# One step's order of a fused attention and expert kernel, written out as a table of words

**Profiler page.** How to read it: one execution, slowest core, us unless ns; L and a number is a source line. 1 busy time by engine, 2 the same in 40 slices (tenths; PEclk the granted TensorE clock), 3 DMA queues, 4 the chain that set the end, 5 groups by cost and what they waited for, 6 DMA issues and landing times.

```text
span 1639.5 us, 18712 instructions
## 1 busy us (share of the span) xinstructions
PE 1362.3 (83%) x6844; PEld 786.6 (48%) x6844; DVE 1279.8 (78%) x1305; ACT 1063.9 (65%) x1855; POOL 973.1 (59%) x746
## 2 busy tenths in 40 slices
PE   5513678799888988899888988899888997999598
PEld 3313545455455445555465445555464545554343
DVE  3999989997979886996979886996969997970000
ACT  3534464767667766767667766777667865775476
POOL 3583556566559547666559547666566647344544
PEclk7767799899999999899999999899999998999899
DMA  5200000000001000000001000000001000100000
GB/s 182 77 0 26 0 27 1 1 27 13 1 1 65 13 1 1 32 33 14 1 1 63 16 1 1 24 16 13 1 1 39 13 1 1 39 13 1 0 14 26
DMA packets 14251, 32.75 MB, mean 20 GB/s; under 512 B 2384, under 2 KB 5328, under 8 KB 13904
## 3 DMA queue, kind: packets, MB, share of 16 engines
q1 hardware_dynamic: 14160, 31.56, 5.4%
HBM read 23.17 MB, written 8.39 MB: 19 GB/s over the span
## 4 chain that ended last, share of the span: by engine, by line
PE 46%; DVE 20%; ACT 17%; POOL 8%; issue 8%; DMA 1%; POOLq 0%; SPq 0%; ACTq 0%; DVEq 0%
PE wbk L533 20%; DVE dacc L1113 17%; PE acc L546 10%; PE wbk L625 6%; ACT gh L730 4%; ACT hb L731 3%; ACT tapb L705 2%; PE wbk L584 2%; POOL dwo L930 2%; PE wbk L635 2%; POOL gl L960 2%; PE wbk L579 1%; ACT dwo L700 1%; PE wbk L611 1%; ACT sum_b L810 1%
## 5 line engine op out<-in xcount | busy, mean ns | idle before, releaser
L1113 DVE SCALAR_TENSOR_TENSOR dacc<-qkvs,dww,dacc 128x930 f32<-128x930 f32 (+4 forms) x954 | 1053.2, 1189 | 0.0
L960 POOL TENSOR_TENSOR gl<-hb,gh 128x512 f16<-128x512 f32 x256 | 303.7, 1188 | 421.8 <-ACT hb L731 421.0
L825 ACT ACTIVATE hb<-wbk,b1s 128x512 f32<-128x512 f32 x256 | 175.5, 685 | 156.4 <-PE wbk L533 156.3
L930 POOL TENSOR_TENSOR dwo<-dwo,tapb 128x992 f32<-128x992 f32 (+1 forms) x104 | 240.2, 2309 | 13.4 <-ACT tapb L705 10.2
L546 PE MATMUL acc<-gh,w2h 128*128 128x512 f16 x512 | 197.0, 385 | 33.5 <-ACT sum_b L764 29.3
L546 PE MATMUL acc<-gh,w2l 128*128 128x512 f16 x512 | 197.8, 386 | 0.0
L546 PE MATMUL acc<-gl,w2h 128*128 128x512 f16 x512 | 197.7, 386 | 0.0
L730 ACT ACTIVATE gh<-hb,ewg 128x512 f16<-128x512 f32 x256 | 182.5, 713 | 9.6 <-DVE ewg L1065 9.6
L533 PE MATMUL wbk<-th,w1h 128*128 128x512 f16 x512 | 154.9, 385 | 33.5 <-ACT qr L807 16.7
L731 ACT ACTIVATE hb<-hb,ewg 128x512 f32<-128x512 f32 x256 | 182.3, 712 | 0.0
L1016 DVE RECIPROCAL den<-den 128x128 f32<-128x128 f32 x32 | 30.4, 949 | 176.7 <-ACT den L804 176.7
(11 more groups left out here) (146 smaller groups left out, 2236.1 us busy)
## 6 DMA issues: line engine op xcount, KB each, us to landing
xa<-x SPq DMA_DIRECT2D x8, 1024.0 KB, 5.0
yr<-x SPq DMA_DIRECT2D x8, 1024.0 KB, 5.0
out<-yr SPq DMA_DIRECT2D x16, 512.0 KB, 2.8
dwo<-w SPq DMA_DIRECT2D x1, 2048.0 KB, 11.0
yr<-w SPq DMA_DIRECT2D x2, 1024.0 KB, 16.6
dwo<-w_qkv SPq DMA_DIRECT2D x1, 768.0 KB, 4.4
wp<-w_proj SPq DMA_DIRECT2D x1, 512.0 KB, 12.6
pw<-w_pw SPq DMA_DIRECT2D x16, 24.0 KB
```

Of the source, the lines that this page charges most:

```text
L825: last = nc.scalar.activation(hb[:, f % GB, :], b[:], ACT.Gelu, bias=b1s[:, f % FT:f % FT + 1], scale=1.0 / (X_SCALE * W_SCALE))
L930: ins = nc.gpsimd.tensor_tensor(d3[:, oy, ox], d3[:, oy, ox], t3[:, iy, ix], ALU.add)
L960: nc.gpsimd.tensor_tensor(gl[:, f % GB, :], hb[:, f % GB, :], gh[:, f % GB, :], ALU.subtract).then_inc(g_low, 1)
L1113: ins = nc.vector.scalar_tensor_tensor(out=dst[:, oy, ox], in0=i3[:, jy, jx], scalar=dww[:, m, tap:tap + 1], in1=a3[:, oy, ox], op0=ALU.mu ...
```

**Timings so far.**

| what | before |
|---|---|
| time, median of 3 runs | 1639.95 us (1638.41 to 1640.2) |
| the profiled execution | 1641.19 us, its span 1639.5 us |
| TensorE matmul busy | 1362.3 us (83%) |
| VectorE busy | 1279.8 us (78%) |
| ScalarE busy | 1063.9 us (65%) |
| GpSimd busy | 973.1 us (59%) |
| granted TensorE clock | 0.935 of full speed |

**Reference program.**

```python
def _L0_conv_ref(x, qkv_w, agg_dw_w, agg_pw_w, proj_w, bn_gamma, bn_beta, bn_mean, bn_var):
    qkv = conv2d(x, qkv_w)                                    # 1x1, 256 -> 768 channels
    agg = conv2d(qkv, agg_dw_w, groups=dw_groups, padding=2)  # depthwise 5x5
    agg = conv2d(agg, agg_pw_w, groups=pw_groups)             # grouped 1x1, groups of 8
    ms = jnp.concatenate([qkv, agg], axis=1)
    t = ms.reshape(B, n_h, 3 * DIM, H * W).transpose(0, 1, 3, 2)
    q = jax.nn.relu(t[..., :DIM])
    k = jax.nn.relu(t[..., DIM:2 * DIM])
    v = jnp.concatenate([t[..., 2 * DIM:], ones], axis=-1)
    kv = jnp.einsum('bhnd,bhne->bhde', k, v)
    out = jnp.einsum('bhnd,bhde->bhne', q, kv)
    out = out[..., :-1] / (out[..., -1:] + EPS_ATT)
    out = conv2d(out.transpose(0, 1, 3, 2).reshape(B, n_h * DIM, H, W), proj_w)
    inv = jax.lax.rsqrt(bn_var + BN_EPS) * bn_gamma
    return out * inv[:, None, None] + (bn_beta - bn_mean * inv)[:, None, None]

def _L0_ffn_ref(x, router_w, W1, b1, W2, b2):
    probs = jax.nn.softmax(x.mean(axis=1) @ router_w.T, axis=-1)
    topk_vals, topk_idx = jax.lax.top_k(probs, TOP_K)
    topk_vals = topk_vals / topk_vals.sum(axis=-1, keepdims=True)
    expert_weights = jnp.einsum('bk,bke->be', topk_vals, pw[topk_idx])
    h = jax.nn.gelu(jnp.einsum('bsd,edf->ebsf', x, W1) + b1[:, None, None, :], approximate=False)
    out_e = jnp.einsum('ebsf,efd->ebsd', h, W2) + b2[:, None, None, :]
    return jnp.einsum('be,ebsd->bsd', expert_weights, out_e)

# x: (8, 256, 32, 32), 6 experts of 341 hidden units
x = x + _L0_conv_ref(_ln_c(x), ...)
t = _to_tokens(x)
t = t + _L0_ffn_ref(_ln_t(t), ...)
x = _from_tokens(t, x)
```

**Modification.** The general loop over steps is replaced. Step 0 is written out on its own. Every later step (also the last, step 8) walks the same table `PLAN`: F gives a block's first product, G the split of the oldest unsplit block, S the second product of the oldest split block, b one base tap, and every other word names an item with its sample as an offset from the step. A step has 32 F, 32 G, 32 S and 18 b. A first product may now run ahead of the splits by up to the ring's 4 buffers, and the second products no longer stand four blocks behind in lockstep. Words whose sample or data do not exist yet give nothing. `KEEP` goes. The numbers at which VectorE does its small tasks move too: the reciprocals of sample j-1 from 16 and 21 to 19 and 21, those of sample j from 62 and 68 to 66 and 69, the routing from 76 and 84 to 77 and 80. No computation is added or left out. The diff, with the middle of the removed loop cut:

```diff
@@ -86,6 +86,8 @@
     stream = [(s, f) for s in range(B) for f in range(NCH * FT)]
     todo = list(stream)
     unsplit = []
+    splits = [0]
+    finished = [0]
 
     def give(*items, n=1):
         for it in items:
@@ -104,26 +106,18 @@
     def add_base(s, a):
         waiting.extend(("base", s, m, i) for m in (a, a + 1) for i in range(base_taps(s, m)))
 
-    def second(k):
-        s, n = stream[k]
+    def second():
+        s, n = stream[finished[0]]
+        finished[0] += 1
         give(("second", s, n))
         if n % FT == FT - 1:
             give(("final", s, n // FT))
 
-    def fill(k):
-        for _ in range(k):
-            if todo and ("low", todo[0][0], 1, CT - 1) in given and (("exp", todo[0][0]) in given or todo[0][1] < 2):
-                i = len(stream) - len(todo)
-                give(("ffn",) + todo.pop(0))
-                while unsplit and ("exp", unsplit[0][0]) in given:
-                    give(("gsplit",) + unsplit.pop(0))
-                unsplit.append(stream[i])
-                if i >= LAG:
-                    second(i - LAG)
-            base(1)
-
-    def left(s):
-        return sum(it[0] == s for it in todo)
+    def first():
+        if todo and ("low", todo[0][0], 1, CT - 1) in given and (
+                ("exp", todo[0][0]) in given or todo[0][1] < 2) and len(stream) - len(todo) < splits[0] + GB:
+            unsplit.append(todo[0] + (len(stream) - len(todo),))
+            give(("ffn",) + todo.pop(0))
 
     def qkv(s, m):
         return [("qkv", s, m, ch) for ch in range(NCH)]
@@ -147,129 +141,91 @@
     add_base(0, 2)
     add_base(0, 4)
 
-    for j in range(B + 1):
-        d, c, a, f = j < B, j >= 1, j + 1 < B, j + 2 < B
-        new, nxt = j - 1, j + 1
-        n = 3 if j == 0 else 1
-        if c:
-            give(*agg(new, 0), *agg(new, 1))
-            fill(1)
-            for t in range(TT):
-                give(("att", new, 1, t))
-                if t in (2, 5):
-                    fill(1)
-                if t == 3:
...
+    for group in norm_in(1)[:2]:
+        give(*group)
+    give(*qkv(0, 0), *qkv(0, 1), n=3)
+    add_base(0, 0)
+    for group in norm_in(1)[2:]:
+        give(*group, n=3)
+    for group in norm_out(1):
+        give(*group)
+    give(*[("tok", 0, t) for t in range(TT)], n=3)
+    give(("relu_q", 0, 0))
+    give(("kv", 0, 0, 0), ("kv", 0, 0, 1), n=3)
+    give(("mask", 0, 0), ("relu_q", 0, 1))
+    give(*[("att", 0, 0, t) for t in range(4)], n=3)
+    give(("scale", 0, 0, 0))
+    give(*[("att", 0, 0, t) for t in range(4, TT)], n=3)
+    give(("scale", 0, 0, 1))
+    give(*[("back", 0, 0, ch, g) for ch in range(NCH) for g in range(2)], n=3)
+    rest()
+    give(*agg(0, 2), *agg(0, 3))
+    give(*qkv(1, 2), *qkv(1, 3))
+    add_base(1, 2)
+    for group in norm_in(2):
+        give(*group)
+        base(1)
+    base(1)
+    give(*agg(0, 4))
+    base(1)
+    give(*agg(0, 5))
+    base(1)
+    for it in qkv(1, 4) + qkv(1, 5):
+        give(it)
+        base(1)
+    add_base(1, 4)
+    give(("kv", 0, 1, 0), ("kv", 0, 1, 1), ("mask", 0, 1))
+    rest()
+
+    for j in range(1, B + 1):
+        for word in PLAN:
+            if word == "F":
+                first()
+            elif word == "G":
+                if unsplit and ("exp", unsplit[0][0]) in given and unsplit[0][2] < finished[0] + GB:
+                    give(("gsplit",) + unsplit.pop(0)[:2])
+                    splits[0] += 1
+            elif word == "S":
+                if finished[0] < splits[0] and (j > 1 or len(stream) - len(todo) - finished[0] > LAG):
+                    second()
+            elif word == "b":
+                base(1)
             else:
-                fill(1)
-            fill(left(new - 1) + 2)
-            give(("exp", new))
-        rest() if j == 0 else None
-        if d:
-            give(*agg(j, 2), *agg(j, 3))
-            if a and c:
-                add_base(nxt, 2)
-        if j == 0:
-            give(*qkv(1, 2), *qkv(1, 3))
-            add_base(1, 2)
-        if d:
-            for group in norm_in(j + 2) if f else [[]] * 5:
-                give(*group)
-                fill(1)
-            fill(1)
-            give(*agg(j, 4))
-            fill(1)
-            give(*agg(j, 5))
-            fill(1)
-            if a:
-                for m in (4, 5):
-                    for it in qkv(nxt, m):
-                        give(it)
-                        fill(1)
-                add_base(nxt, 4)
-            else:
-                fill(4)
-            give(("kv", j, 1, 0))
-            fill(2)
-            give(("kv", j, 1, 1))
-            fill(1)
-            give(("mask", j, 1))
-            while left(new) > KEEP and new >= 0:
-                fill(1)
-            if j == 0:
-                rest()
-    k = len(stream)
-    fill(k)
+                name, s, *where = word.split(".")
+                s = j + int(s)
+                it = (name, s, *map(int, where))
+                if 0 <= s < B:
+                    give(it)
+                    if it[0] == "qkv" and it[2] % 2 and it[3]:
+                        add_base(s, it[2] - 1)
+        while finished[0] < splits[0] and j == B:
+            second()
+    while finished[0] < len(stream):
+        if unsplit and unsplit[0][2] < finished[0] + GB and (not todo or len(unsplit) > 1):
+            give(("gsplit",) + unsplit.pop(0)[:2])
+            splits[0] += 1
+        if finished[0] < splits[0] - (LAG - 2 if todo else 0):
+            second()
+        first()
     rest()
-    give(("gsplit",) + stream[-1])
-    for i in range(k - LAG, k):
-        second(i)
     return o
 
 
-KEEP = 9
+PLAN = """
+G agg.-1.0.0 agg.-1.0.1 agg.-1.1.0 agg.-1.1.1 b att.-1.1.0 att.-1.1.1 S att.-1.1.2 F S S G att.-1.1.3
+scale.-1.1.0 att.-1.1.4 att.-1.1.5 att.-1.1.6 qkv.0.0.0 qkv.0.0.1 att.-1.1.7 S qkv.0.1.0 scale.-1.1.1
+qkv.0.1.1 G F F F G S back.-1.1.0.0 back.-1.1.0.1 b S G F S back.-1.1.1.0 back.-1.1.1.1 tok.0.0 G F b G
+proj.-1.0.0 tok.0.1 tok.0.2 b proj.-1.0.1 tok.0.3 high.1.0.0 low.1.0.0 high.1.0.1 tok.0.4 low.1.0.1
+proj.-1.1.0 tok.0.5 tok.0.6 tok.0.7 b proj.-1.1.1 squares.-1.1.0 squares.-1.1.1 sums.-1.1 F S relu_q.0.0
+kv.0.0.0 kv.0.0.1 mask.0.0 G F G relu_q.0.1 b stats.-1.1 rnorm.-1.1 att.0.0.0 att.0.0.1 b att.0.0.2
+att.0.0.3 rbc.-1.1.0 rbc.-1.1.1 apply.-1.1.0 apply.-1.1.1 F scale.0.0.0 att.0.0.4 att.0.0.5 att.0.0.6
+att.0.0.7 qkv.1.2.0 high.-1.1.0 S high.-1.1.1 scale.0.0.1 F qkv.1.2.1 low.-1.1.0 low.-1.1.1 back.0.0.0.0
+back.0.0.0.1 back.0.0.1.0 S back.0.0.1.1 qkv.1.3.0 F qkv.1.3.1 G S logits.-1 agg.0.2.0 F agg.0.2.1 agg.0.3.0
+exp.-1 b G G agg.0.3.1 S G F S b squares.2.0.0 squares.2.0.1 sums.2.0 G b F S S b S stats.2.0 rnorm.2.0 G G
+F G S b F rbc.2.0.0 rbc.2.0.1 F b agg.0.4.0 G S apply.2.0.0 F apply.2.0.1 F F G S S G S agg.0.4.1 S G
+agg.0.5.0 agg.0.5.1 qkv.1.4.0 F G qkv.1.4.1 F S G F G S S qkv.1.5.0 F G F G S F S G F G b kv.0.1.0 F S G
+kv.0.1.1 qkv.1.5.1 b F F S mask.0.1 b G S G S b G b S F F
+""".split()
 BANKED = ("qkv", "agg", "kv", "stats", "rbc", "att", "back", "proj", "tok", "logits", "ffn")
 ORDER = schedule()
 FILL = {it: n for n, it in enumerate([it for it in ORDER if it[0] in BANKED])}
@@ -1074,8 +1030,8 @@
                     ew_task(s, s % 2)
 
 
-            OF_LAST = {16: ("rden", 1, 0), 21: ("rden", 1, 1), 76: ("max",), 84: ("route",)}
-            OF_THIS = {62: ("rden", 0, 0), 68: ("rden", 0, 1)}
+            OF_LAST = {19: ("rden", 1, 0), 21: ("rden", 1, 1), 77: ("max",), 80: ("route",)}
+            OF_THIS = {66: ("rden", 0, 0), 69: ("rden", 0, 1)}
             OF_FIRST = {92: ("rden", 0, 0), 98: ("rden", 0, 1)}
 
             for s in range(B + 1):
```

More of the change, by code:

```diff
@@ L148, in schedule @@
     add_base(0, 4)
-    for j in range(B + 1):
-        d, c, a, f = j < B, j >= 1, j + 1 < B, j + 2 < B
-        new, nxt = j - 1, j + 1
-        n = 3 if j == 0 else 1
-        if c:
-            give(*agg(new, 0), *agg(new, 1))
-            fill(1)
-            for t in range(TT):
-                give(("att", new, 1, t))
-                if t in (2, 5):
-                    fill(1)
-                if t == 3:
-                    give(("scale", new, 1, 0))
-            give(("scale", new, 1, 1))
-        if j == 0:
-            for group in norm_in(1)[:2]:
-                give(*group)
-        if d:
-            give(*qkv(j, 0), *qkv(j, 1), n=n)
-            add_base(j, 0)
-            if j == 0:
[L171 to L175, removed]
-            fill(1)
-            give(("back", new, 1, 0, 0), ("back", new, 1, 0, 1))
-            fill(1)
-            give(("back", new, 1, 1, 0), ("back", new, 1, 1, 1))
-            fill(1)
[L181 to L184, removed]
-        else:
[L186 to L192, removed]
-        if d:
[L194 to L197, removed]
-            fill(1)
-            give(("stats", new, 1), ("rnorm", new, 1))
-            fill(1)
[L201 to L216, removed]
-            if a:
[L218 to L224, removed]
-            else:
```

(37 more changed lines are left out.)

**Predicted.** The prediction took TensorE's list, with its waits for ScalarE and GpSimd, to bound the kernel. Seven full steps at 5.5 us won make 38 us, with start and tail unchanged: 1640 - 38 = 1602 us, range 1572 to 1634 us.

**After the run.** The kernel now needs 2.8% less time.

The changed kernel takes 1594.93 us (median of 4 runs, 1592.2 to 1595.73) against 1640.08 us of the kernel before in the same job. The ratio is 0.9716, with a 95% interval of 0.9691 to 0.9742: 2.8% faster, 45 us.

The account below looks back on a forecast made before the run.

Parts of the forecast that it names:

- TensorE's list sets the step: Middle step: TensorE's list, with its waits for ScalarE and GpSimd, sets the time; VectorE is ahead by 18 us.
- only its idle time can be won: Middle step: no work is added or removed, so only TensorE's idle 18 us of 175 us can be won.
- the moved reciprocals add nothing: VectorE's reciprocals, moved by 3 and 4 taps, give it more lead but add nothing to the sum.
- the start stays as it is: Start of the kernel, left unchanged in the sum, as was the tail: no time won there.
- the 8 us a step of VectorE's waiting: Waiting that the moved reciprocals were to take off VectorE, about 8 us a step, without shortening the kernel.
- The size of the sum: Whole kernel: 7 x 5.5 = 38 us won, from 1640 to 1602 us.
- seven full steps at 5.5 us: Full steps: each was to win 5 to 6 us, together 38 us.
- blocks spread singly, so that something independent stands in front of a drain: First products, splits and second products placed singly fill TensorE's waits at drains or scalings; 5 to 6 us a step.
- a third of the idle: Middle step: 5 to 6 us taken as won, about a third of TensorE's 18 us idle time.
- second products too close to their splits: TensorE waits more often for ScalarE and GpSimd: 2 us a step more, 1654 us; chance of slower 0.13.

**Why the prediction was right in direction and size, and which of its steps missed.**

The time is 1594.9 us, 2.8% under before; forecast were 1602 us, from 38 us won where 45 were.

**That TensorE's list sets the step: held in the middle steps, not at both ends. That only its idle time can be won: missed in part.** The change took a middle step from 184.6 to 177.2 us. Of the 7.4 us, 6.0 are idle time of TensorE (19.2 to 13.2 us), and 1.4 are matmuls that ran faster, a term that the prediction had put at nothing. Over the whole kernel it is 9 of 45.5 us. In the last two full steps of the changed kernel VectorE is no longer ahead: it comes to a reciprocal without waiting, and TensorE stands 3.12 and 5.19 us for its taps. In the first step of the kernel before it is not ahead either, as the next point shows.

**That the moved reciprocals add nothing: held for the step, missed for the start.** With VectorE's new numbers alone on the old order the step stayed at 184.4 us, and with the old numbers on the new order at 177.5 us. But the first of these took 1631.9 us instead of 1641.0: the numbers won 9 us in the first two steps. The sum had said that the start stays as it is. There VectorE works without a gap up to the first sample's routing, and with the new numbers the routing was done 9.4 us earlier (299.5 instead of 308.9 us). In the changed kernel the numbers made no difference that could be told (1597.8 against 1594.9 us, with overlapping intervals). Also the 8 us a step of VectorE's waiting did not vanish; in a step that TensorE's list sets, VectorE's idle time is the step less its own work. With the new numbers on the old order its waiting at the reciprocals fell from 27.3 to 21.9 us a step, and 5.4 us came up at the routing.

**The size of the sum: near, by terms that were off in opposite directions, and so in part by luck.** The step had been taken as 175 us, a stretch cut by round numbers; between one event and its next return it is 184.6 us. And "seven full steps at 5.5 us" were in truth four middle steps that gave 32 us (9.2 and three times 7.6), two last full ones that gave 13.4 us, 3 us at the end, and 3 us lost at the start. A middle step gave 7.4 to 7.6 us, a third more than the 5.5 us of the sum, and there were six full steps and not seven.

**The mechanism, "blocks spread singly, so that something independent stands in front of a drain": only a part of it.** The main cause of the gain is the order as a whole: which item stands in front of which on each of the three engines that walk the list. Moving VectorE's small tasks alone gave 9 of the 45 us, and in the new order moving them back cost nothing that could be told. The order needs both halves of the table. With the new places of blocks but the old order of the other items the kernel took 1658.9 us; with the new order of the other items but split and second product tied to the first product, 1659.1 us; both are slower than before. What the new order removes is four waits of 12.6 us a step together (the accumulators' drain 4.65, the scaled attention 3.0, the drains of transposes 2.7 and of the attention 2.25); what it pays is 8.65 us in three others. That is a net of 3.95 us; the rest of the 6.0 us is in smaller waits. Against the 19.2 us of idle time the removed waits alone would have been two thirds; a forecast that counts only those over-states, one that takes a third of the idle came near, without a reason for the third.

**Named and shown by a small edit:** moving back four words of the next sample's input norm, so that its last piece stands right in front of the squares that overwrite its tile, took the time from 1594.9 to 1617.0 us, half of the gain. ScalarE stood 3.53 us at the squares, and TensorE 2.52 us for the bank that ScalarE had yet to drain.

**What the prediction had not seen: the splits.** Tying only the splits to the first products again, with the second products' places kept, took 1654.0 us. A split is work of ScalarE and GpSimd, but both do it in the list's order. The sample's first split needs the routing; placed in front of the norm's sums it made GpSimd stand 3.40 us, and TensorE's product of the sums stood 4.20 us (1.57 in the changed kernel). ScalarE drained another bank only behind three splits, and TensorE stood 2.29 us for it. Not all of it is the splits: with them tied the last drain of the previous sample's accumulators also came in front of the norm, and GpSimd's 3.47 us for it lie before the product that spreads the norm, which stood 6.07 us (4.55 in the changed kernel). No run takes the two apart.

**A stall of TensorE costs more than its idle time.** From the changed kernel to the one with tied splits the step grew 11.2 us: 6.1 us idle and 5.0 us of the same matmuls running longer. The windows of the kernel with tied splits show the granted clock, in the column behind the five busy times, at the lower level of 1.2 GHz (0.50) right behind the stall of 6.07 us:

```profile
890.00:896.00 6.00, 5.45 (x21) 4.27 (x22) 6.00 (x6) 1.20 (x2) 2.71 (x4) 0.50 0.52 183
```

and the 16 spreading matmuls took 3.76 us there; the same ones took 2.02 us where TensorE had been busy but for 0.7 us. In the changed kernel the stall of 4.55 us has the same effect (clock 0.50, 3.75 us). The length of the stall does not decide it: in the kernel with the old word order the same product stood 3.54 us in one step and 3.55 us in the next, with the same matmuls and nearly the same gaps in front for 12 us; the first time the 16 matmuls took 3.75 us (clock 0.50), the second time 2.02 us (clock 1.00). The Trainium skill's page "TensorE: Matmul & The Clock Gate", section "What's actually happening", puts it so: "the default state is throttled, and activity releases the throttle." The traces agree in the direction, with 3.76 us behind a stall against 2.02 us in a busy stretch.

**The rival, second products too close to their splits: did not happen.** TensorE waited for a split's low half 0.5 us in two middle steps of the changed kernel together.

What stays open: whether the 9 us of VectorE's numbers come from the routing's number alone, as the traces suggest, and what part of the two last full steps' 13.4 us is the same effect as in the middle; no run takes these apart.

**What to carry to other kernels.**

Where several in-order engines walk one list, an item that the bounding engine never touches can still stall it: look for an engine that stands in front of an item with a late input or a tile still being read, with a drain or a reduction behind it that the bounding engine needs. Judge an order as a whole, since here each half of a good order alone was slower than the old one, and put items that need a late result (a split that needs the routing) behind those that do not. Read a step between two returns of one event, never from round window bounds, and count for each stall removed also the slower matmuls that stood behind it.

**What the runs showed of the hardware that was not expected.**

Stalls of TensorE of 3.7 to 7.6 us were followed by matmuls at about half the rate (16 of them in 3.62 to 3.76 us instead of 2.02 to 2.05), one of 2.5 us also (3.66 us), while of two of 3.54 and 3.55 us with nearly the same work in front one was (3.75 us) and one was not (2.02 us). Over a step the same 852 matmuls kept TensorE busy for 164.0 to 169.0 us, by the order alone.

Two small VectorE instructions of the routing (128x11) took 0.49 us together where GpSimd was idle and 3.53 us where GpSimd was working; the product behind them (128x242) took 0.41 and 1.32 us. In the changed kernel this adds most of the 5 us by which VectorE's busy time in a step grew. The runs show the coincidence in several kernels; none was made to test it.
